# Moving the gate multiply of two expert layers from GpSimd to VectorE, and the last stage's gate chain one tile step earlier

### Which function is being tuned?

```python
x = x + _L0_gnn_ref(_layernorm(x), adj, adj, L0_gnn_weight, L0_gnn_bias)
x = x + ffn0(_layernorm(x))          # experts with gelu
x = x + _L1_gnn_ref(_layernorm(x), adj, L1_gnn_weight, L1_gnn_bias)   # rsqrt(rowsum)-scaled (adj + I) @ (x @ W) + b
x = x + ffn1(_layernorm(x))          # experts with relu

# ffn0: 8 experts, softmax over 8 logits, the best 2 kept and normalised in c (N x 8)
for e in range(8):
    h = gelu(tokens @ w1[e] + b1[e])             # 128 -> 128
    out += c[:, e:e + 1] * (h @ w2[e] + b2[e])
# ffn1: 8 experts, softmax over the best 2 logits in c
h = relu(einsum('td,edh->teh', x, W1) + b1)      # 128 -> 256
out = einsum('ted,te->td', einsum('teh,ehd->ted', h, W2) + b2, c)
```

### What was edited?

GpSimd's multiplies by c go to VectorE, and GpSimd has nothing to do in the two stages.

In layer 0 the operation is the same, on another engine: VectorE multiplies expert e+2 right after the rest of expert e.

In the last stage ScalarE's relu pass over z disappears. VectorE reads z from PSUM, adds the bias and multiplies by c in one instruction; ScalarE takes relu as it rounds; VectorE takes the larger of the value and 0 in the instruction that forms the rest. Since c is not negative, relu may come after the multiply. VectorE then has two passes of 128x512 a tile step in place of one, and ScalarE one in place of two.

Normalisation, transpose, logits, gates, weights and the copy of c stand one tile step earlier on every engine, the store of c three steps before where it was (end of panel p in place of step 1 of panel p+1, with the broadcast loads that follow one or two steps earlier).

```diff
 # layer 0's experts
-            @block.gpsimd
-            def _(pool):
-                pool.sem_inc(scaled, 8)
-                with pool.Fori(0, PANELS) as p:
-                    for e in range(E):
-                        pool.wait_ge(gelu_done, p * E + (e + 5))
-                        pool.wait_ge(cb_in[e], p * 16 + 16)
-                        nc.gpsimd.tensor_tensor(h0[:, e, :], h0[:, e, :], cb0[:, e, :], ALU.mult
-                                                ).then_inc(scaled, 1)
             @block.vector
+                def scale(p, e):
+                    v.wait_ge(gelu_done, p * E + (e + 5))
+                    v.wait_ge(cb_in[e], p * 16 + 16)
+                    nc.vector.tensor_tensor(h0[:, e, :], h0[:, e, :], cb0[:, e, :], ALU.mult).then_inc(scaled, 1)
...
                     for e in range(E):
                         v.wait_ge(hH_done, p * E + (e + 1))
                         nc.vector.tensor_tensor(hL0[:, e % 2, :], h0[:, e, :], hH0[:, e % 2, :].bitcast(F32),
                                                 ALU.subtract).then_inc(hL_done, 1)
+                        if e + 2 < E:
+                            scale(p, e + 2)
+                        elif not last:
+                            scale(p + 1, e + 2 - E)
...
 # last stage, DMA queue
-                        if ffn and t == 1:
-                            sp.wait_ge(ct3_ready, p - 1)
-                            sp.dma_start(c1_dram[bass.ds((p - 2) * E, E), :], ct1[:]).then_inc(c3_out, 16)
-                        if ffn and t == 2:
+                        if ffn and t == 0:
                             load_c(p - 2, 0)
-                        if ffn and t % 2 and t >= 3:
-                            load_c(p - 2, (t - 1) // 2)
+                        if ffn and t % 2 and t < PANELS - 1:
+                            load_c(p - 2, (t + 1) // 2)
...
+                        if chain and t == PANELS - 1:
+                            sp.wait_ge(ct3_ready, p * 1)
+                            sp.dma_start(c1_dram[bass.ds((p - 1) * E, E), :], ct1[:]).then_inc(c3_out, 16)
 # ScalarE
-                def relu(c, s):
-                    act.wait_ge(z3_done, c * S + (s + 1))
-                    act.wait_ge(hL3_done, c * S + (s + 1))
-                    nc.scalar.activation(h1[:, s % 4, :], ZB[s % 2][:], ACT.Relu, bias=b1s1[:, s // 2, s % 2:s % 2 + 1]
-                                         ).then_inc(relu_done, 1)
-
-                def round_h(c, s):
+                def relu_h(c, s):
                     act.wait_ge(scaled3, c * S + (s + 9))
                     act.wait_ge(y3_done, c * S + (s + 1))
-                    nc.scalar.activation(hH1[:, s % 2, :], h1[:, s % 4, :], ACT.Copy).then_inc(hH3_done, 1)
+                    nc.scalar.activation(hH1[:, s % 2, :], h1[:, s % 4, :], ACT.Relu).then_inc(hH3_done, 1)
...
 # GpSimd
-                        nc.gpsimd.tensor_tensor(h1[:, s % 4, :], h1[:, s % 4, :], cb1[:, (s // 2) % 4, :], ALU.mult
-                                                ).then_inc(scaled3, 1)
 # VectorE
+                def scale(c, s):
+
+                    v.wait_ge(z3_done, c * S + (s + 1))
+                    v.wait_ge(cb3_in[(s // 2) % 4], (c * 2 + (s // 8 + 1)) * 16)
+                    nc.vector.scalar_tensor_tensor(out=h1[:, s % 4, :], in0=ZB[s % 2][:],
+                                                   scalar=b1s1[:, s // 2, s % 2:s % 2 + 1],
+                                                   in1=cb1[:, (s // 2) % 4, :], op0=ALU.add, op1=ALU.mult
+                                                   ).then_inc(scaled3, 1)
+
                 def rest_h(c, s):
                     v.wait_ge(hH3_done, c * S + (s + 1))
-                    nc.vector.tensor_tensor(hL1[:, s % 2, :], h1[:, s % 4, :], hH1[:, s % 2, :].bitcast(F32),
-                                            ALU.subtract).then_inc(hL3_done, 1)
+                    nc.vector.scalar_tensor_tensor(out=hL1[:, s % 2, :], in0=h1[:, s % 4, :], scalar=0.0,
+                                                   in1=hH1[:, s % 2, :].bitcast(F32), op0=ALU.max, op1=ALU.subtract
+                                                   ).then_inc(hL3_done, 1)
...
                         if ffn:
                             rest_h(p - 2, t)
+                        if ffn and t + 2 < S:
+                            scale(p - 2, t + 2)
+                        if chain and t + 2 >= S:
+                            scale(c, t + 2 - S)
...
-                        if chain and t == 6:
+                        if chain and t == 5:
                             norm3(c, odd)
-                        if chain and t == 8:
+                        if chain and t == 7:
                             v.wait_ge(n3H_done, p * 1)
...
+                        if chain and t == 9:
+                            gates(p)
                         if chain and t == 10:
-                            gates(p)
-                        if chain and t == 11:
                             weights(p)
 # TensorE
                 def z(c, s, par):
-                    pe.wait_ge(relu_done, c * S + (s + 3))
+                    pe.wait_ge(scaled3, c * S + (s + 7))
```

More of the change, by code:

```diff
@@ L1009, in _ @@
                 nc.scalar.activation(w2H1[:], W1RAW, ACT.Copy).then_inc(stageH_done, 1)
-            @block.gpsimd
-            def _(pool):
-                pool.sem_inc(scaled, 8)
-                with pool.Fori(0, PANELS) as p:
-                    for e in range(E):
-                        pool.wait_ge(gelu_done, p * E + (e + 5))
-                        pool.wait_ge(cb_in[e], p * 16 + 16)
-                        nc.gpsimd.tensor_tensor(h0[:, e, :], h0[:, e, :], cb0[:, e, :], ALU.mult
-                                                ).then_inc(scaled, 1)
             @block.vector
             def _(v):
+                def scale(p, e):
+                    v.wait_ge(gelu_done, p * E + (e + 5))
+                    v.wait_ge(cb_in[e], p * 16 + 16)
+                    nc.vector.tensor_tensor(h0[:, e, :], h0[:, e, :], cb0[:, e, :], ALU.mult).then_inc(scaled, 1)
                 v.sem_inc(hL_done, 8)
+                v.sem_inc(scaled, 8)
                 v.wait_ge(stageH_done, 1)
@@ L1039, in stats_rows2, with panel @@
                     ins.then_inc(stats3_done, 1)
-                def panel(p, odd, first=False):
+                def panel(p, odd, first=False, last=False):
                     for e in range(E):
@@ L1049, in panel @@
                             stats_rows2(p - 1, p)
+                scale(0, 0)
+                scale(0, 1)
                 panel(0, 0, first=True)
@@ L1054, in _ @@
                     panel(g * 2 + 2, 0)
-                panel(PANELS - 1, 1)
+                panel(PANELS - 1, 1, last=True)
                 rows2(PANELS - 1, 1, PANELS)
@@ L1252, in program @@
         z3_done = sem("z3_done")
-        relu_done = sem("relu_done")
         scaled3 = sem("scaled3")
@@ L1353, in panel @@
                     for t in range(PANELS):
-                        if chain and t == 8:
+                        if chain and t == 7:
                             act.wait_ge(n3_turned, p * 1)
                             nc.scalar.activation(n3H[:, 1 - odd, :], M1[:], ACT.Copy).then_inc(n3H_done, 1)
-                        if chain and t == 13:
+                        if chain and t == 12:
                             act.wait_ge(c3_turned, p * 1)
@@ L1363, in panel @@
                             split(p + 1, 0)
-                        if chain and t == 11:
+                        if chain and t == 10:
                             act.wait_ge(shifted3, p * 1)
@@ L1367, in panel @@
                         if ffn:
[L1368 to L1372, removed]
+                            relu_h(p - 2, t)
                         if chain and t == 0:
@@ L1383, in _ @@
                 act.sem_inc(y3_copied, 1)
-                act.sem_inc(relu_done, 4)
                 split(0, 0)
                 over_panels(act, panel)
[L1388 to L1394, removed]
-                        nc.gpsimd.tensor_tensor(h1[:, s % 4, :], h1[:, s % 4, :], cb1[:, (s // 2) % 4, :], ALU.mult
-                                                ).then_inc(scaled3, 1)
             @block.vector
@@ L1526, in panel @@
                         assert ch.n == CHAIN3, ch.n
+                v.sem_inc(scaled3, 8)
                 v.sem_inc(lo3_done, 8)
@@ L1591, in panel @@
                             turn(oT, M1).then_inc(o_turned, 1)
-                        if chain and t == 7:
+                        if chain and t == 6:
                             pe.wait_ge(n3_ready, p * 1)
                             turn(nb3, M1).then_inc(n3_turned, 1)
-                        if chain and t == 9:
+                        if chain and t == 8:
                             pe.wait_ge(n3L_done, p * 1)
@@ L1606, in panel @@
                             last.then_inc(logits3_done, 1)
-                        if chain and t == 12:
```

(1 more changed line is left out.)

### What did one profiled run look like?

The page is one execution under the profiler, slowest core; times in us unless marked ns, Lnnn a source line. Parts: engine busy times, 40 slices in busy tenths (PEclk is TensorE's granted clock), DMA queues, the critical chain, the costliest instruction groups (busy, mean ns, idle before and its releaser), DMA issues. The chain is left out here.

```text
span 2735.8 us, 37522 instructions
## 1 busy us (share of the span) xinstructions
PE 2469.2 (90%) x10845; PEld 1832.4 (67%) x10845; DVE 2456.7 (90%) x4300; ACT 1502.6 (55%) x2002; POOL 1529.8 (56%) x943
## 2 busy tenths in 40 slices
PE   3999999999999995689965999999999999999997
PEld 2666766666666675566644777777777777777775
DVE  7999899989989989877888989999999999999987
ACT  3433433443433431177755776766667667677665
POOL 1999798897978853277855033333333333333336
PEclk8999999999999998599987999999999999999999
DMA  6888788887888852064543977777766767677742
GB/s 227 337 336 337 295 336 323 326 335 301 336 302 322 330 193 79 4 155 130 149 127 107 368 283 253 259 259 254 260 250 244 264 249 254 247 265 260 252 178 62
DMA packets 208777, 673.40 MB, mean 246 GB/s; under 512 B 15377, under 2 KB 118881, under 8 KB 137953
## 3 DMA queue, kind: packets, MB, share of 16 engines
q1 hardware_dynamic: 204482, 669.90, 68.1%
q10 hardware_dynamic: 4128, 1.61, 0.3%
HBM read 662.51 MB, written 8.95 MB: 245 GB/s over the span
## 5 line engine op out<-in xcount | busy, mean ns | idle before, releaser
L1395 POOL TENSOR_TENSOR h<-h,cb 128x512 f32<-128x512 f32 x256 | 434.5, 1700 | 806.0 <-ACT h L1343 615.2
L548 POOL TENSOR_TENSOR accP<-accP,prod 128x512 f32<-128x512 f32 x450 | 762.4, 1694 | 70.3 <-DVE e_rows L575 11.1
L1406 DVE TENSOR_TENSOR lo<-raw,hi 128x1024 fp32r<-128x1024 f32 x512 | 654.2, 1310 | 58.4 <-ACT hi L1337 50.0
L1337 ACT ACTIVATE hi<-raw 128x1024 fp32r<-128x1024 f32 x512 | 536.7, 1059 | 265.4 <-PE bank L1550 243.1
L484 ACT ACTIVATE hi<-raw 128x1024 fp32r<-128x1024 f32 x272 | 287.6, 1060 | 546.9 <-PE bank L648 532.0
L583 DVE TENSOR_TENSOR lo<-raw,hi 128x1024 fp32r<-128x1024 f32 x272 | 514.7, 1932 | 0.0
L654 PE MATMUL bank<-raw,g 128*128 128x512 f32 x960 | 432.4, 593 | 0.0
L575 DVE CUSTOM_DVE_ANT_0 prod<-bank,raw 128x512 f32<-128x512 f32 x544 | 343.1, 685 | 84.2 <-PE bank L618 76.2
L1548 PE MATMUL bank<-hi,gH 128*128 128x512 f32 x1024 | 402.2, 393 | 12.3 <-DVE lo L1406 12.3
L1549 PE MATMUL bank<-lo,gH 128*128 128x512 f32 x1024 | 400.5, 391 | 0.0
L1550 PE MATMUL bank<-hi,gL 128*128 128x512 f32 x1024 | 400.4, 391 | 0.0
(11 more groups left out here) (211 smaller groups left out, 3872.9 us busy)
## 6 DMA issues: line engine op xcount, KB each, us to landing
raw<-adj_tiles SPq DMA_DIRECT2D x512, 1024.0 KB, 5.0
cb<-c_dram SPq DMA_DIRECT2D x256, 256.0 KB, 5.4
raw<-adj_rows SPq DMA_DIRECT2D x40, 1024.0 KB, 7.4
bt<-x SPq DMA_DIRECT2D x16, 256.0 KB, 2.8
xb_dram<-xn SPq DMA_DIRECT2D x16, 256.0 KB, 2.3
nb<-xb_dram SPq DMA_DIRECT2D x16, 256.0 KB, 5.2
out<-oT SPq DMA_DIRECT2D x16, 256.0 KB, 2.5
stage<-w ACTq DMA_DIRECT2D x2, 512.0 KB, 15.5
```

The lines of the kernel that those rows point to most:

```text
L548: nc.gpsimd.tensor_tensor(acc, old, prod[:, u.n % 2, m * W:(m + 1) * W], ALU.add).then_inc(acc_step, 1)
L1337: nc.scalar.activation(hi3[:, (2 * t + h) % 4, :], raw3[:, t % RING3, h * HALF:(h + 1) * HALF], ACT.Copy).then_inc(hi3_done, 1)
L1395: nc.gpsimd.tensor_tensor(h1[:, s % 4, :], h1[:, s % 4, :], cb1[:, (s // 2) % 4, :], ALU.mult).then_inc(scaled3, 1)
L1406: nc.vector.tensor_tensor(lo3[:, slot, :], raw3[:, t % RING3, h * HALF:(h + 1) * HALF], hi3[:, slot, :].bitcast(F32), ALU.subtract).then_i ...
```

### How long did it take before?

| what | value |
|---|---|
| median of 3 runs | 2743.87 us (2741.31 to 2750.26) |
| the profiled execution's own time | 2737.6 us |
| its span | 2735.8 us |
| TensorE busy | 2469.2 us (90%) |
| VectorE (DVE) busy | 2456.7 us (90%) |
| ScalarE (ACT) busy | 1502.6 us (55%) |
| GpSimd (POOL) busy | 1529.8 us (56%) |
| mean granted TensorE clock | 0.966 of full speed |

### What did the forecast say?

The prediction took VectorE to set the last stage's pace, with TensorE close behind after the change. Gains of 59 us (14 panels), 12 (final panels) and 25 (layer 0) sum to 96 us, giving 2648 us, range 2600 to 2700.

### Did it help?

New time over old: 0.9592, so faster.

The changed kernel takes 2631.43 us (median; 2630.09 to 2632.9) against 2742.59 us in the same runs: a ratio of 0.9592, 95% interval 0.9574 to 0.9609, or 111 us less.

What follows compares the result with a forecast made beforehand.

Steps and rivals of the forecast that it cites:

- VectorE sets the pace of the last stage: Last stage: VectorE bounds a panel of 76.3 us; after the change it needs about 67 us a panel.
- TensorE would need about 68 us a panel, and the two engines would mesh to 72: Last stage: TensorE without its 8.3 us wait needs 68 us; not meshing fully with VectorE, the panel takes 72.
- 4.2 us over 14 panels, 59 us: Last stage, the 14 panels with both tiles and experts: each 4.2 us shorter, 59 us in all.
- 25 us in layer 0's experts: Layer 0's experts: half of TensorE's 48.0 us wait for VectorE's rest goes, 25 us for the stage.
- 12 us for the panels without tiles: Final panels of the last stage, without tiles: a whole link of the chain goes, 12 us gained.
- The earlier chain only keeps c in time: Gate chain: moving it only keeps c early enough for the multiply now in VectorE's order; no gain counted.
- The way to the other side: Long VectorE operations stay, 16 new passes add up to 10 us to each of 14 panels: near 2830 us; slower 0.09.

### Why the prediction came out near

The forecast was 2648 us in a range of 2600 to 2700; 2631.43 was measured. The main cause of the 111 us is that GpSimd's multiplies had held VectorE. While GpSimd multiplied, reading two tiles of SBUF, a VectorE operation with two SBUF inputs that started later stood until GpSimd was done, and the profile counted it as busy. Three numbers show it. Taking the reads from the kernel before, with every VectorE instruction and every link kept (GpSimd's shortened to a write of 0.52 us), brought it from 2743.7 to 2591.4 us. Putting reads that nobody waits for beside the changed kernel brought it from 2631.4 to 2789.8. And in that run a VectorE operation on 4 columns lasted 0.98 in place of 0.16 us and ended 0.01 us after GpSimd's.

The kernel before shows the same. Its rest (what VectorE subtracts to get the low part of a split operand) that started at 1963.72 us and took 1.78 in place of 0.68 met this multiply:

```profile
1963.25 1.70 POOL L1395 TENSOR_TENSOR h<-h,cb 128x512 f32<-128x512 f32 x1 [4.65 <-ACT h L1343]
```

The multiply ended at 1964.95, the rest 0.55 us later. Of 157 rests between 1700 and 2450 us, 61 took over 1.5 us; in all 61 a multiply had started earlier, and they ended 0.55 us after it on average. In 28 others the rest kept its 0.68 us beside a multiply, and that multiply took 2.2 us on average, where 1.28 is its shortest: there GpSimd stood.

The Trainium skill, "SBUF — State Buffer", section "Who interferes with whom", states the same: a VectorE instruction with two SBUF inputs contends with a GpSimd instruction that reads SBUF and not with one that only writes it. The Trainium skill, "SBUF — State Buffer", section "Summary: rules for kernel authors", has the second of the two to issue blocked until the first has finished. The traces agree: the rest took 1435 ns on average where a multiply ran beside it, 679 where none did, and 685 beside pure writes.

Point by point:

- **VectorE sets the pace of the last stage: right.** VectorE's busy time per panel, worked out from its share of 750 us and the mean length of ten panels between ScalarE's copies of the normalised input, was 707.10/750 x 76.6 = 72.2 us before, 697.29/750 x 71.8 = 66.8 after (67 was forecast), and 611.64/750 x 69.8 = 56.9 with the reads taken away from the kernel before. That last one runs the same VectorE instructions as before, so 72.2 - 56.9 = 15.3 us of each panel were time held. The new pass takes 66.8 - 56.9 = 9.9 us of that back; the difference of 5.4 us is the gain in VectorE's load, and the panel became 4.8 us shorter.
- **TensorE would need about 68 us a panel, and the two engines would mesh to 72: the panel was met, the floor too low.** With VectorE out of the way TensorE was busy 748.80 of 750 us and the panel took 69.8 us. The forecast took off the whole 82.0 us for which weight loads had waited on VectorE's rest; the matmuls behind them had waited 48.5 us (63 times) in the same stretch, 4.9 us a panel and not 8.3; the measured floor lies between the two sums, 68 and 71.7. The 72 did not follow from the 67 and 68 beside it. It was a judgement, and that it came within 0.2 us of the 71.8 measured is luck in part. About 2 us a panel still go to meshing.
- **4.2 us over 14 panels, 59 us: mis-sized.** Between the first and the last copy of the graph layer's result the 14 panels gained 66.3 us, 4.7 each: the panel before was 76.6 us on average and not the 76.3 of the one that was read, and the panel after was 71.8. The panel ahead of them, which was left out, gained 2.7.
- **25 us in layer 0's experts: near.** The stage, from the first gelu to the last copy of y, took 244.1 us before and 214.4 after, 29.7 less; up to the first copy of the graph layer's result 28.6 were gained.
- **12 us for the panels without tiles, since a whole link of the chain goes: this step failed.** The gain there was 7.1 us (72.5 to 65.4), and ScalarE's pass is hardly any of it: with the relu pass back on ScalarE this part took 66.6 us, 1.2 more. The rests averaged 1081 ns in it before and 687 after, so being held was a cost there too. But ScalarE's rounding also waited 11.4 us for GpSimd's multiply there, and 2.7 for VectorE's pass after the change, so GpSimd's turn may have its share; no run separates the two.
- **The earlier chain only keeps c in time: right that it gains nothing, but it was not needed either.** One step later, with the store and loads of c at their new places, the kernel took 2633.5 us, and VectorE waited 9.5 us for c in the whole execution.
- **The way to the other side, long operations that are not GpSimd's doing and stay: refuted** by both runs on the reads. Its 2830 us was also short of its own terms: 10 us in each of 14 panels over 2744 gives 2884.

So the terms missed both ways: the last stage's panels and layer 0 gained about 14 us more than forecast, the end 5 us less. The 2648 us came out nearer than the terms by themselves: that part is luck.

The 40 us between the changed kernel and the one before with only the reads removed (2631.4 and 2591.4) are roughly what the multiply by c costs on VectorE, together with meshing; that run does not multiply by c, so it is a bound and no version.

### What carries over to other kernels?

Work given to GpSimd is not free for VectorE when both read SBUF: the price stands in VectorE's own busy time. Look for one operation with one shape in two lengths, here 0.68 and 1.78 us, and compare the difference with GpSimd's operation (1.29 us undisturbed); if VectorE bounds the stage, doing the work on VectorE itself can be cheaper than being held. A busy share says nothing of this: VectorE was 90% busy before and after. Ask which engine bounds a stage before counting a link that goes: with a pass of 256 operations put back on ScalarE, 57% busy with it, the kernel took only 5.9 us more.

### What did the runs show of the hardware that was not expected?

An operation with one input in PSUM and one in SBUF was not held. In the kernel before VectorE adds the expert layer's result, in PSUM, to x (512 columns) beside a multiply that had started 0.5 us earlier (start, us, instruction; the output shares the tile oT):

```profile
1985.79 1.74 POOL L1395 TENSOR_TENSOR h<-h,cb 128x512 f32<-128x512 f32 x1 [4.11 <-ACT h L1343]
1986.30 0.69 DVE L1420 TENSOR_TENSOR oT<-bank,x 128x512 f32<-128x512 f32 x1
```

Nine of ten such additions between 1700 and 2450 us ran beside a multiply and averaged 682 ns, against 678 with GpSimd idle. The new pass, which also reads PSUM and one SBUF tile, kept its 744 ns in the run with reads put back beside it, but that says little: GpSimd's operation starts there when the pass ends, and only 11 of 154 passes ran beside one.

Some operations with a single tile as input were held as well. The cast on 8 columns took 1283 ns in the kernel before, beside a multiply each time, 161 with GpSimd idle and 195 beside a write. A reciprocal on 4 columns was not held: 178 ns beside a read in the run with reads put back, and 178 with GpSimd idle.

And how much GpSimd holds up depends on when it starts: with as many GpSimd operations, the rest was hit before (1111 ns on average) and not at all in the run with reads put back (683 ns), where the split took 1430 ns in place of 1218.
